# Last attention step of a small language-model tower: two more score units take their maxima from the rows, and three side tasks move one part later

### What is the reference?

```python
def reference(x, ...):
    h = tok(x, emb_table, conv_w)                      # embedding, grouped convolution, relu
    h = h + attn(layernorm(h), Wq, Wk, Wv, Wo)         # q, k, v; softmax(q k^T / 8) v; @ Wo^T; + its input
    h = h + ffn(layernorm(h), ...)

def ffn(x, ...):
    normed = (x - mu) / sqrt(var + 1e-5) * ln_g + ln_b
    x_attn = normed @ attn_w.T + attn_b + x
    hdn = gelu(einsum('meti,ehi->meth', tok(x_attn), fc1_w) + fc1_b)    # 8 experts, fixed shares of tokens
    y = einsum('meth,edh->metd', hdn, fc2_w) + fc2_b
    return gelu(y @ next_w.T + next_b)
```

### Which lines change?

In the last step, units 6 and 7 of the first half (part 3) get their maxima by the fourth term instead of VectorE's fill; 4 and 5 had that before. "n2" moves from parts 2 and 3 to 3 and 4, "n1" from 4 and 5 to 5 and 6, "nt" from part 4 to 5, and "xa" from part 6 to 7 ("last den" of the first half stays in part 6). Since slots are dealt out in the order of the list, "last den" and "xa" take other banks of the ring of three.

```diff
-FFN_ITEMS = {(STEPS - 1, 4): [("nt",)], (STEPS - 1, 6): [("xa",), ("last den", 0)]}
-LAST_NORMS = {1: [("roots",)], 2: [("n2", 0)], 3: [("n2", 1)], 4: [("n1", 0)], 5: [("n1", 1)]}
+FFN_ITEMS = {(STEPS - 1, 5): [("nt",)], (STEPS - 1, 6): [("last den", 0)], (STEPS - 1, 7): [("xa",)]}
+LAST_NORMS = {1: [("roots",)], 3: [("n2", 0)], 4: [("n2", 1)], 5: [("n1", 0)], 6: [("n1", 1)]}
...
-UNFILLED = LATE_PLANES + BEHIND_Q + FIRST_PLANES + [(STEPS - 1, 4, 0), (STEPS - 1, 5, 0)]
+UNFILLED = LATE_PLANES + BEHIND_Q + FIRST_PLANES + [(STEPS - 1, kc, 0) for kc in (4, 5, 6, 7)]
```

### What did one profiled run look like?

How to read it: one execution, slowest core, us unless ns; L and a number is a source line. 1 busy time by engine, 2 the same in 40 slices (tenths; PEclk the granted TensorE clock), 3 DMA queues, 4 the chain that set the end, 5 groups by cost and what they waited for, 6 DMA issues and landing times.

```text
span 390.4 us, 6725 instructions
## 1 busy us (share of the span) xinstructions
PE 379.4 (97%) x2382; PEld 222.4 (57%) x2382; DVE 270.1 (69%) x476; ACT 273.3 (70%) x388; POOL 293.1 (75%) x145
## 2 busy tenths in 40 slices
PE   8999999999999999999999999999999998999996
PEld 7756545554464455445545544555447444489995
DVE  6998677777868786777768777868775664665222
ACT  3666656678958886896888688868972787337753
POOL 3080476969999999999999999999999597700021
PEclk9999999999999999999999999999999999999999
DMA  4001002101212021103111331241024105000001
GB/s 141 12 0 40 15 3 57 54 3 55 58 54 55 3 56 56 56 10 82 20 56 52 77 98 50 57 162 57 3 57 164 54 3 162 0 2 15 14 29 54
DMA packets 28228, 19.45 MB, mean 50 GB/s; under 512 B 21248, under 2 KB 23680, under 8 KB 28196
## 3 DMA queue, kind: packets, MB, share of 16 engines
q1 hardware_dynamic: 27620, 18.05, 16.7%
q10 hardware_dynamic: 576, 0.98, 0.8%
HBM read 17.72 MB, written 1.17 MB: 48 GB/s over the span
## 4 chain that ended last, share of the span: by engine, by line
PE 90%; DVE 5%; ACT 2%; issue 2%; DVEq 0%
PE psum L669 29%; PE psum L658 24%; PE psum L596 11%; PE psum L584 5%; PE psum L605 4%; PE psum L726 4%; PE psum L715 4%; PE psum L560 3%; PE psum L680 2%; PE psum L535 1%; PE psum L621 1%; PE psum L623 1%; PE psum L734 1%; ACT probs L855 1%; PE psum L509 1%
## 5 line engine op out<-in xcount | busy, mean ns | idle before, releaser
L1088 DVE TENSOR_REDUCE half_maxes<-psum 128x1 f32<-128x512 f32 x232 | 149.0, 684 | 36.6 <-PE psum L596 35.8
L855 ACT ACTIVATE probs<-psum 128x1024 f32<-128x1024 f32 x128 | 124.7, 1022 | 60.3 <-PE psum L658 59.8
L669 PE MATMUL psum<-probs,v_all 128*64 128x512 f32 x512 | 123.7, 604 | 0.0
L1305 POOL TENSOR_TENSOR sums<-sums,probs 128x1024 f32<-128x1024 f32 x31 | 74.5, 2402 | 3.4 <-ACT probs L855 3.4
L1305 POOL TENSOR_TENSOR odd_sum<-odd_sum,probs 128x1024 f32<-128x1024 f32 x31 | 74.4, 2400 | 0.0
L669 PEld LDWEIGHTS psum<-probs,v_all 128*64 128x64 f32 x512 | 31.2, 136 | 62.8 <-issue 44.3
L1305 POOL TENSOR_TENSOR sums<-probs 128x1024 f32<-128x1024 f32 x16 | 38.1, 2379 | 31.0 <-ACT probs L855 31.0
L1133 DVE TENSOR_SCALAR psum<-max_plane 128x512 f32<-128x512 f32 (+1 forms) x50 | 40.5, 822 | 28.4 <-ACT probs L855 26.6
L596 PE MATMUL psum<-k_round,q_round 64*128 64x512 f32 x256 | 57.0, 446 | 2.0 <-DVE half_maxes L1088 1.1
L596 PEld LDWEIGHTS psum<-k_round,q_round 64*128 64x128 f32 x256 | 24.0, 183 | 53.9 <-DVE half_maxes L1088 41.4
L658 PE MATMUL psum<-q_round,k_round 64*128 64x512 f32 x256 | 52.4, 404 | 2.2 <-DVE psum L1133 2.2
(11 more groups left out here) (123 smaller groups left out, 451.3 us busy)
## 6 DMA issues: line engine op xcount, KB each, us to landing
max_plane<-rows_scratch SPq DMA_DIRECT2D x16, 512.0 KB, 3.7
inv_sb<-inv_scratch SPq DMA_DIRECT2D x14, 256.0 KB, 4.0
max_rows_of<-maxes SPq DMA_DIRECT2D x128, 0.5 KB, 2.0
v_all<-in_fc SPq DMA_DIRECT2D x4, 512.0 KB, 5.8
fc_late<-in_fc SPq DMA_DIRECT2D x4, 512.0 KB, 5.6
out_h<-probs SPq DMA_DIRECT2D x8, 128.0 KB, 1.8
v_all<-in_w ACTq DMA_DIRECT2D x3, 256.0 KB, 3.6
woT<-in_wo SPq DMA_DIRECT2D x1, 256.0 KB, 3.6
```

The lines of the kernel that those rows point to most:

```text
L669: last = pe.matmul(out_bank[head_rows(h), :], v_all[:, s, kc, head_rows(h)], probs[unit(s, kc, half) % TILES][:, h, :], start=(kc == 0), s ...
L855: last = act.activation(probs[u % TILES][:, heads, :], source, ACT.Exp, scale=SCALE)
L1088: dve.reduce_max(half_maxes[:, h, qc, keys:keys + 1], slot[:, h, :], AX.X).then_inc(maxed, 1)
L1305: pool.tensor_tensor(chain[:, :, :], first[:, :, :], probs[kc][:, :, :], ALU.add).then_inc(own, 1)
```

### What were the times without the change?

| | |
|---|---|
| median of 3 runs | 392.33 us (392.24 to 392.68) |
| profiled execution, its own time | 392.45 us |
| its span | 390.4 us |
| PE busy | 379.4 us (97%) |
| DVE, ACT, POOL busy | 270.1, 273.3, 293.1 us (69, 70, 75%) |
| chain that ended last | PE 90%, DVE 5%, ACT 2%, issue 2% |
| granted clock of TensorE | 9 tenths or more in each of 40 slices |

### Faster or slower?

Change in run time: -0.41%.

The changed kernel takes 390.85 us (median of 5 runs, 390.81 to 390.95), against 392.68 us for the kernel before in the same comparison: the ratio is 0.9959, with a 95% interval of 0.9948 to 0.997. The span of the profiled execution falls from 390.4 to 388.6 us.

What follows compares the result with a forecast made beforehand. The prediction took TensorE to bound the last step and the tail behind it. Its terms, -1.15 + 0.4 - 1.11 + 0.6 = -1.3 us, gave 391.1 us, with a range of 390.2 to 392.3.

Steps and rivals of the forecast that it cites:

- TensorE bounds the stretch, so what is saved there reaches the end whole.: Last step and tail, 304 to 340 us: TensorE stands still only four times, so savings there should reach the end whole.
- Taking the maxima by rows removes the waits of part 3.: Part 3, first half: without fills, unit 6 needs only unit 4's exponential, over in time; 1.15 us of waits go.
- Two fourth terms cost 0.4 us.: Part 3, units 6 and 7: the fourth term makes two units cost 1.86 instead of about 1.6 us; 0.4 us taken.
- The transposes, moved, cover what part 6 waited for.: Part 6, second half: the transposes' own 1 us covers the exponentials and fills, so 1.11 us of waits go.
- TensorE waits 0.6 us for the norms ahead of the transposes.: Part 5: copy and norms end 2.1 us after part 4's attention product, scores take 1.6 us; TensorE waits about 0.6 us.
- xa in part 7 finds its norms ready.: Part 7: the product xa should find its norms ready; moving it and the transposes adds no work to TensorE.
- The way to a slower time: Behind the last scores: xa waits for the last norms, its copies delay experts and table load; 394.0 us, slower 0.09.

### Why was the prediction right, with the waits for the fills sized too small?

The main cause of the gain: TensorE bounds the last step, and the change takes away the four waits in which it stood still there for VectorE to put maxima into PSUM (the fill of a score unit). By starts of rows these cost 2.93 us. The change pays 0.47 us for two fourth terms, the products by which TensorE itself subtracts the maxima, and 0.79 us for new waits; 2.93 - 0.47 - 0.79 = 1.67 us is the gain seen at the start of the tail (1.73 us) to within 0.06. The time went from 392.68 to 390.85 us, ratio 0.9959 (0.9948 to 0.997). The prediction was 391.1 us, by a sum of -1.3 us.

- *"TensorE bounds the stretch, so what is saved there reaches the end whole."* Right. The experts' first product begins at 338.23 in place of 339.96 us, and from there the rest takes 50.4 us in both kernels.
- *"Taking the maxima by rows removes the waits of part 3."* Right in mechanism: the next scores begin 1.86 us behind the attention product's start in place of 2.91. The size was off: the prediction took the recorded idle, 0.98 + 0.17 = 1.15 us, and the waits cost 1.05 + 0.43 = 1.48 us by starts. With this part of the change alone the experts began 1.01 us sooner (391.58 us against 392.45, ratio 0.998, 0.9971 to 0.9988), where the prediction's terms give 0.75.
- *"Two fourth terms cost 0.4 us."* Nearly: two units with rows take 2.07 us from start to start, two filled ones 1.60, so 0.47 us. The two rows that the prediction compared, 1.86 and 1.59 us, differ by 0.27 us only and do not give 0.4: they follow different work. Two rows of the chain of before that both stand between products of line 596 differ by 0.48 us:

```profile
288.93 1.38 PE psum L658 x12
...
292.84 1.86 PE psum L658 x16
```

  A term is two matmuls, one for each head, on different halves of the array's rows. Each is recorded as 0.39 us, and the two cost 0.23 us together. The Trainium skill says in "TensorE: Matmul & The Clock Gate", section "Part 3: Packing small matmuls — row/col tiling", that small matmuls placed on different tiles of the array run concurrently in it. The trace agrees: eight matmuls of the attention product, each on all 128 rows, take 1.87 us, so one of them takes the 0.23 us of a pair on 64 rows each.
- *"The transposes, moved, cover what part 6 waited for."* The waits went (2.89 to 1.87 us, and 2.02 to 1.59 us), 1.45 us by starts where 1.11 were predicted from recorded idle. The cause of the old wait is mainly the norm group of 1.65 us ahead of the exponentials in ScalarE's queue. With no norms between them, and the transposes back in part 4, the exponentials began 1.01 us behind the first scores in place of 2.15, and 0.33 of the 1.45 us were left. With the transposes put into part 6 instead and the norms left where the change has them, the exponentials began 2.16 us behind the scores, the waits returned (0.63 and 0.16 us recorded) and the experts began 0.72 us later than in the changed kernel. The Trainium skill says in "PSUM — Partial Sum Buffer", section "Engine vs sequencer instructions", that ScalarE's queue is strictly first in, first out. Both runs agree, by the 1.01 and 2.16 us. The transposes alone did not cover everything, though: by an estimate from these rows, with no wait ahead of them unit 5 would begin 1.60 + 0.99 + 1.87 + 0.80 = 5.26 us behind part 5's first scores, and its fill ends 5.54 us behind them (325.34 - 319.80). The wait for the norms covered the rest, so it is not a pure loss.
- *"TensorE waits 0.6 us for the norms ahead of the transposes."* Right in mechanism, too small in size. The prediction set 2.1 us of copy and norms against 1.6 us of scores, which makes 0.5 and not 0.6, and by starts the stretch costs 2.39 - 1.60 = 0.79 us. The 2.1 us were counted from the recorded end of the attention product. From the start of the scores to the end of the norms it is 2.25 us (319.80 to 322.05), and the transposes begin 0.14 us after that (322.19). Within this stretch unit 3 of the second half is 0.21 us late: it begins 1.01 us behind unit 2, at 320.81, as VectorE's two fills end at 320.75 us. Before, the transposes lay ahead of these scores and covered that. Here this lateness adds nothing, as the norms end later still. With the transposes in part 6 it did cost, 0.31 us. With the norms, the transposes and xa moved but units 6 and 7 still filled (ratio 0.9981, 0.9972 to 0.999) the experts began 0.66 us sooner, which is 1.45 us less the 0.79.
- *"xa in part 7 finds its norms ready."* Right: the last norm ends at 329.84 us, xa begins at 330.95 us. The way to a slower time (waits at xa and ahead of the experts of 1.5 us each) did not come: the copies behind xa end at 336.0 us, and the experts follow the attention product with no wait.

Two things were sized wrongly. Recorded idle was read as the price of a wait, which made the gains in parts 3 and 6 too small by 0.33 and 0.34 us. The wait for the norms was taken as 0.6 in place of 0.79 us. With 0.07 us for the fourth terms this gives -1.7 in place of -1.3. That the sum missed by 0.4 us and not by 0.7 is luck: the costs were too small as well.

Part 3 has a like cause for its waits, which the prediction did not look for. In the kernel before, its fills hang on part 2's exponentials, and these stand behind a table load of 1.28 us on ScalarE, 2.61 us behind the first scores of part 2 (307.54 to 310.15):

```profile
308.86 1.28 ACT L855 ACT_TABLE_LOAD   x1
310.15 1.94 ACT L855 ACTIVATE probs<-psum 128x1024 f32<-128x1024 f32 x2
...
311.21 2.36 DVE L1133 TENSOR_SCALAR psum<-max_plane 128x1024 f32<-128x1024 f32 x2 [0.20 <-ACT probs L855]
```

No run moved that load, so its share in the waits is read from the rows and not shown by an experiment.

### What carries over to other kernels?

On an engine that bounds a stretch, price a wait by the distance between the starts of the rows around it, against the same pair of rows where nothing is waited for. When a wait ends with a fill, go back to what stood in the queue ahead of the work that it follows: here a side task of 1.65 us on ScalarE delayed VectorE and so TensorE. Moving the side task away left 0.33 of the 1.45 us; laying other TensorE work into the gap took all of them and brought 0.79 us of new waits. Work that is moved to cover one wait uncovers the place it leaves: look there for what it had covered. Here that was 0.21 us, free where a longer wait followed, and 0.31 us where none did.

### What did the runs show of the hardware that was not expected?

The recorded idle of TensorE is less than a wait costs. The second fill wait of a part is recorded as 0.17 and 0.16 us and costs 0.43 us each time: the unit behind it begins 1.13 and 1.12 us after the one ahead in place of 0.80, and the next item 0.90 us after it in place of 0.80. All four are recorded as 2.26 us and cost 2.93 us. The wait of 0.21 us ahead of unit 3 is in no row of TensorE's matmuls; only the row of its weight load names VectorE's fill. The Trainium skill says in "Perfetto Trace Analysis", section "Tensor Engine Instruction (MATMUL, LD_WEIGHTS)", that the profiler's end of a matmul is an estimate and not observed. The trace agrees as far as ends go: matmuls of one kind are given 0.39 us while they follow each other at 0.23 us, and idle counted from such an end is short.

The further 0.10 us behind a resumed unit lies between its first and second pair of matmuls (0.34 us in place of 0.24). In the kernel before, the weights of unit 7's first pair, which had to wait, are loaded from 313.62 us on, when its matmuls begin; those of the second unit of part 4, which had not, from 317.96 us on, 0.22 us ahead of its matmuls (318.18):

```profile
313.62 0.19 PEld L658 LDWEIGHTS psum<-q_round,k_round 64*128 64x128 f32 x2 [0.60 <-DVE psum L1133]
313.62 0.51 PE L658 MATMUL psum<-q_round,k_round 64*128 64x512 f32 x2 [0.17 <-DVE psum L1133]
...
317.96 0.19 PEld L658 LDWEIGHTS psum<-q_round,k_round 64*128 64x128 f32 x2
...
318.18 0.40 PE L658 MATMUL psum<-q_round,k_round 64*128 64x512 f32 x2
```

That the load, no longer hidden, is what makes the resumed unit late fits these rows and was not tested by a run.
